# Turning a tile's probabilities half a step later in a software-pipelined attention, with a fifth values buffer

## The diff under test

The first tile's probabilities of unit u-3 are turned in the middle of step u in place of its start. The second tile's are turned at the start of the next step. The product with the values moves to that next step, ahead of the second turn of query and key, and the projection of the same unit stays at the end of that step. ScalarE's and VectorE's lists follow. Since unit e's values are now read in step e+4, in which unit e+4's values are written, the ring has five buffers in place of four; the fifth is carved from free space in the arena. GpSimd's list is as it was.

```diff
+def v_slot(e):
+    return e % U0 % 5
@@ buffers
-        ra, rb, qkh, qkl, smx, pth, ptl, ench, encl = carve(arena,
+        ra, rb, qkh, qkl, smx, pth, ptl, ench, encl, vh5, vl5 = carve(arena,
...
+        v_hi = [vh0[:, z] for z in range(4)] + [vh5.rearrange("p (t h) -> p t h", t=TT)]
+        v_lo = [vl0[:, z] for z in range(4)] + [vl5.rearrange("p (t h) -> p t h", t=TT)]
@@ TensorE
                 def at0(u, lo=0):
-                    if lo <= u - 3 < lo + U0:
-                        p_turn(u - 3, 0)
+                    if lo <= u - 4 < lo + U0:
+                        p_turn(u - 4, 1)
                     if lo <= u - 2 < lo + U0:
                         scores(u - 2)
                     if lo <= u - 1 < lo + U0:
                         qk_turn(u - 1, 0)
                     if lo < u < lo + U0:
                         qkv(u, 0)
+                    if lo <= u - 4 < lo + U0:
+                        encode(u - 4)
                     if lo <= u - 1 < lo + U0:
                         qk_turn(u - 1, 1)
                     if lo <= u - 3 < lo + U0:
-                        p_turn(u - 3, 1)
+                        p_turn(u - 3, 0)
                     if lo < u < lo + U0:
                         qkv(u, 1)
                     if lo <= u - 4 < lo + U0:
                         project(u - 4)
                     for item in MID_AT0.get(u, []):
                         stage(item)
-                    if lo <= u - 3 < lo + U0:
-                        encode(u - 3)
@@ ScalarE
                         key_norm(u - 1, 0)
-                    if lo <= u - 3 < lo + U0:
-                        p_hi(u - 3, 0)
+                    if lo <= u - 4 < lo + U0:
+                        p_hi(u - 4, 1)
...
                         stats(u, 0)
-                    if lo <= u - 3 < lo + U0:
-                        p_hi(u - 3, 1)
+                    if lo <= u - 4 < lo + U0:
+                        enc_high(u - 4)
                     if lo <= u - 1 < lo + U0:
                         qk_hi(u - 1, 1)
+                    if lo <= u - 3 < lo + U0:
+                        p_hi(u - 3, 0)
                     if lo <= u - 2 < lo + U0:
                         exps(u - 2, 0)
@@ VectorE
                 def at0(u, lo=0):
+                    if lo <= u - 4 < lo + U0:
+                        p_lo(u - 4, 1)
                     if lo <= u - 1 < lo + U0:
                         qk_lo(u - 1, 0)
-                    if lo <= u - 3 < lo + U0:
-                        p_lo(u - 3, 0)
                     if lo <= u - 2 < lo + U0:
                         mask_max(u - 2)
                     if lo < u < lo + U0:
                         rope_products(u, 0)
-                    if lo <= u - 3 < lo + U0:
-                        p_lo(u - 3, 1)
+                    if lo <= u - 4 < lo + U0:
+                        enc_low(u - 4)
                     if lo <= u - 1 < lo + U0:
                         qk_lo(u - 1, 1)
+                    if lo <= u - 3 < lo + U0:
+                        p_lo(u - 3, 0)
                     if lo <= u - 2 < lo + U0:
                         invert_sums(u - 2, 0)
```

More of the change, by code:

```diff
@@ L227, in carve @@
             return found
-        ra, rb, qkh, qkl, smx, pth, ptl, ench, encl = carve(arena,
+        ra, rb, qkh, qkl, smx, pth, ptl, ench, encl, vh5, vl5 = carve(arena,
             [(768, F32), (768, F32), (768, F16), (768, F16), (2 * 768, F32), (384, F16), (384, F16),
-             (256, F16), (256, F16)])
+             (256, F16), (256, F16), (128, F16), (128, F16)])
+        v_hi = [vh0[:, z] for z in range(4)] + [vh5.rearrange("p (t h) -> p t h", t=TT)]
+        v_lo = [vl0[:, z] for z in range(4)] + [vl5.rearrange("p (t h) -> p t h", t=TT)]
         ra = ra.rearrange("p (t k h) -> p t k h", t=TT, k=3)
@@ L829, in encode @@
                         wait(gu_read, 0)
-                    v = e % 4
-                    mm3(bank[6][:, 0:T], (vh0[:, v, 0, :], vl0[:, v, 0, :]),
+                    vh, vl = v_hi[v_slot(e)], v_lo[v_slot(e)]
+                    mm3(bank[6][:, 0:T], (vh[:, 0, :], vl[:, 0, :]),
                         (pth[:, 0:2, :], ptl[:, 0:2, :]), True, True)
-                    mm3(bank[6][:, T:2 * T], (vh0[:, v, 0, :], vl0[:, v, 0, :]),
+                    mm3(bank[6][:, T:2 * T], (vh[:, 0, :], vl[:, 0, :]),
                         (pth[:, 2:4, :], ptl[:, 2:4, :]), True, False)
-                    last = mm3(bank[6][:, T:2 * T], (vh0[:, v, 1, :], vl0[:, v, 1, :]),
+                    last = mm3(bank[6][:, T:2 * T], (vh[:, 1, :], vl[:, 1, :]),
                                (pth[:, 4:6, :], ptl[:, 4:6, :]), False, True)
@@ L1140, in stats @@
                     wait(qkv_mm, 2 * e + t + 1)
-                    nc.scalar.activation(vh0[:, e % 4, t, :], bank[t][:, 3 * P:4 * P], ACT.Copy, scale=1.0 / WS)
+                    nc.scalar.activation(v_hi[v_slot(e)][:, t, :], bank[t][:, 3 * P:4 * P], ACT.Copy, scale=1.0 / WS)
                     for k in range(3):
@@ L1176, in p1_hi, with enc_high @@
                         nc.scalar.activation(p1h[:, y, a:b], p1[:, y, a:b], ACT.Copy).then_inc(at_hi.handle, 1)
+                def enc_high(e):
+                    wait(enc_mm, e + 1)
+                    nc.scalar.activation(ench[:, :, :, :].rearrange("p t k n -> p (t k n)"), bank[6][:, :],
+                                         ACT.Copy).then_inc(enc_hi.handle, 1)
                 def at0(u, lo=0):
@@ L1198, in at0 @@
                         exps(u - 2, 1)
-                    for mid in MID_AT0.get(u, []):
-                        stage(mid)
-                    if lo <= u - 3 < lo + U0:
-                        wait(enc_mm, u - 2)
-                        nc.scalar.activation(ench[:, :, :, :].rearrange("p t k n -> p (t k n)"), bank[6][:, :],
-                                             ACT.Copy).then_inc(enc_hi.handle, 1)
+                    for item in MID_AT0.get(u, []):
+                        stage(item)
                 def stage(item):
@@ L1396, in rope_products @@
                     wait(qkv_act, 2 * e + t + 1)
-                    nc.vector.scalar_tensor_tensor(out=vl0[:, e % 4, t, :], in0=bank[t][:, 3 * P:4 * P],
-                                                   scalar=1.0 / WS, in1=vh0[:, e % 4, t, :],
+                    nc.vector.scalar_tensor_tensor(out=v_lo[v_slot(e)][:, t, :], in0=bank[t][:, 3 * P:4 * P],
+                                                   scalar=1.0 / WS, in1=v_hi[v_slot(e)][:, t, :],
                                                    op0=ALU.mult, op1=ALU.subtract)
@@ L1431, in invert_sums, with enc_low @@
                         .then_inc(p_recip.handle, 1)
+                def enc_low(e):
+                    wait(enc_hi, e + 1)
+                    nc.vector.tensor_tensor(encl[:, :, :, :].rearrange("p t k n -> p (t k n)"), bank[6][:, :],
+                                            ench[:, :, :, :].rearrange("p t k n -> p (t k n)"),
+                                            ALU.subtract).then_inc(enc_lo.handle, 1)
                 def at0(u, lo=0):
+                    if lo <= u - 4 < lo + U0:
+                        p_lo(u - 4, 1)
                     if lo <= u - 1 < lo + U0:
                         qk_lo(u - 1, 0)
-                    if lo <= u - 3 < lo + U0:
-                        p_lo(u - 3, 0)
                     if lo <= u - 2 < lo + U0:
@@ L1453, in at0 @@
                         invert_sums(u - 2, 1)
[L1454 to L1458, removed]
                 def weighed(v):
```

## The program it belongs to

```python
q = jnp.einsum('btd,ndh->btnh', x, q_kernel)
kv = jnp.einsum('bsd,ckdh->cbskh', x, kv_kernel)
k, v = (kv[0], kv[1])
q = apply_rope(rms_norm(q, q_norm_scale), positions)
k = apply_rope(rms_norm(k, k_norm_scale), positions)
mask = (j <= i) & (i - j < WINDOW)
logits = jnp.einsum('btkgh,bskh->bkgts', qg * ATTN_SCALE, k)
logits = jnp.where(mask[None, None, None], logits, jnp.finfo(logits.dtype).min)
probs = jax.nn.softmax(logits, axis=-1)
enc = jnp.einsum('bkgts,bskh->btkgh', probs, v).reshape(B, T, N, H)
return jnp.einsum('btnh,nhd->btd', enc, out_kernel)
```

## The kernel as it stood

| | |
|---|---|
| time, median of 3 runs | 2851.96 us (2850.18 to 2858.47) |
| profiled execution, its own time | 2855.7 us |
| its span in the profile | 2853.6 us |
| PE busy | 2435.1 us (85%) |
| DVE busy | 2223.3 us (78%) |
| ACT busy | 1657.1 us (58%) |
| POOL busy | 1522.1 us (53%) |
| L792 PE (probabilities turned) | 136.5 us busy, 105.9 us idle before it |
| L1286 POOL (probabilities normalised) | 396.8 us busy, 97.3 us idle before it |

### Its profile

The page is one execution under the profiler, slowest core; times in us unless marked ns, Lnnn a source line. Parts: engine busy times, 40 slices in busy tenths (PEclk is TensorE's granted clock), DMA queues, the critical chain, the costliest instruction groups (busy, mean ns, idle before and its releaser), DMA issues.

```text
span 2853.6 us, 71711 instructions
## 1 busy us (share of the span) xinstructions
PE 2435.1 (85%) x22617; PEld 1818.8 (64%) x22617; DVE 2223.3 (78%) x5896; ACT 1657.1 (58%) x5029; POOL 1522.1 (53%) x1932
## 2 busy tenths in 40 slices
PE   3698888888888988989889898898888888888987
PEld 2367665676655856667666676667665676655866
DVE  7787787878778796877878768787787877778686
ACT  3684457745477364863658545684457735477364
POOL 2583347834487244852458524684347833487244
PEclk7899999999999999999999999999999999999999
DMA  6100100001000100001000010000100001000110
GB/s 234 71 5 8 47 6 17 5 15 43 5 14 5 31 28 17 1 9 31 24 17 5 5 36 19 17 5 5 48 7 17 5 9 50 6 13 5 29 30 9
DMA packets 60843, 68.08 MB, mean 24 GB/s; under 512 B 6505, under 2 KB 53226, under 8 KB 60043
## 3 DMA queue, kind: packets, MB, share of 16 engines
q1 hardware_dynamic: 60430, 63.07, 7.1%
HBM read 46.20 MB, written 16.85 MB: 22 GB/s over the span
## 4 chain that ended last, share of the span: by engine, by line
PE 46%; DVE 21%; issue 13%; POOL 9%; ACT 6%; DVEq 1%; POOLq 0%; ACTq 0%
PE banks L734 11%; PE banks L736 11%; PE banks L735 11%; POOL arena L1286 5%; DVE small L1504 3%; PE banks L792 2%; ACT arena L1160 2%; PE banks L991 2%; ACT arena L1143 2%; POOL arena L1302 1%; DVE hf L1379 1%; PE banks L748 1%; DVE arena L1390 1%; DVE arena L1415 1%; DVE xs L1380 1%
## 5 line engine op out<-in xcount | busy, mean ns | idle before, releaser
L1344 POOL TENSOR_TENSOR farena<-farena 128x256 f16<-128x256 f32 x352 | 240.0, 685 | 497.5 <-ACT farena L1231 497.5
L1286 POOL TENSOR_SCALAR arena<-arena,small 128x128 f32<-128x128 f32 (+1 forms) x516 | 396.8, 780 | 97.3 <-DVE small L1430 97.2
L1335 POOL TENSOR_TENSOR arena<-arena 128x1024 f16<-128x1024 f32 x128 | 273.5, 2136 | 310.0 <-ACT arena L1176 309.8
L735 PE MATMUL banks<-htl,whi 128*128 128x256 f16 x1536 | 427.9, 279 | 0.0
L736 PE MATMUL banks<-hth,wlo 128*128 128x256 f16 x1536 | 427.7, 278 | 0.0
L734 PE MATMUL banks<-hth,whi 128*128 128x256 f16 x1536 | 427.3, 278 | 0.0
L1222 ACT ACTIVATE farena<-banks 128x256 f32<-128x256 f32 x352 | 134.7, 383 | 315.8 <-PE banks L736 261.6
L1302 POOL TENSOR_TENSOR arena<-arena 128x384 f32<-128x384 f32 x262 | 262.3, 1001 | 45.2 <-DVE arena L1403 45.2
L1169 ACT ACTIVATE arena<-banks 128x1536 f32<-128x1536 f32 x128 | 185.6, 1450 | 168.1 <-PE banks L999 167.9
L1160 ACT ACTIVATE arena<-arena,small 128x128 f32<-128x128 f32 (+1 forms) x516 | 279.2, 554 | 0.0
L734 PE MATMUL banks<-whi,hth 128*128 128x512 f16 (+2 forms) x652 | 224.4, 351 | 29.1 <-PEq L585 29.1
(11 more groups left out here) (223 smaller groups left out, 8140.4 us busy)
## 6 DMA issues: line engine op xcount, KB each, us to landing
arena<-in_wall_dram SPq DMA_DIRECT2D x16, 730.0 KB, 6.3
gate<-gates_dram SPq DMA_DIRECT2D x32, 256.0 KB, 3.5
stacks<-vl SPq DMA_DIRECT2D x48, 128.0 KB, 2.9
qst<-stacks SPq DMA_DIRECT2D x128, 48.0 KB
kst<-stacks SPq DMA_DIRECT2D x128, 48.0 KB
xin<-in_x_dram SPq DMA_DIRECT2D x18, 256.0 KB, 2.7
stacks<-q1h SPq DMA_DIRECT2D x32, 128.0 KB, 2.4
out_dram<-xs SPq DMA_DIRECT2D x16, 256.0 KB, 2.6
```

Of the source, the lines that this page charges most:

```text
L735: nc.tensor.matmul(dst, lhs[0], rhs[1], start=False, stop=False, skip_group_check=skip)
L1286: nc.gpsimd.tensor_scalar(a, a, ri0[:, y, 2 * t + k:2 * t + k + 1], None, ALU.mult).then_inc(p_norm.handle, 1)
L1335: nc.gpsimd.tensor_tensor(p1l[:, y, 0:1024], p1[:, y, 0:1024], p1h[:, y, 0:1024], ALU.subtract).then_inc(lo_pool.handle, 1)
L1344: nc.gpsimd.tensor_tensor(fl[:, z, :], fa[:, (n - 1) % 3, :], fh[:, z, :], ALU.subtract)\
```

## Forecast, written ahead of the run

No engine was taken as full; a ring of waits through GpSimd's normalisation and the first tile's turn set the 8.29 us step. Terms -36, +16 and -6 us gave -26 us: 2826 us, range 2785 to 2856.

## Measured

The edit hardly moved the run time (-0.25%).

| | before | changed |
|---|---|---|
| time, median | 2852.19 us (14 runs) | 2846.90 us (14 runs) |
| ratio to before, 95% interval | | 0.9975 (0.9964 to 0.9986) |
| profiled span | 2853.6 us | 2845.8 us |
| idle of POOL before the normalisation (L1286, now L1297) | 97.3 us | 72.2 us |

The change made the kernel 0.25% faster: 5.3 us, where 26 us had been forecast. The direction was right and the size a fifth. The two profiled executions lie 7.8 us apart.

The account below looks back on a forecast made before the run.

Parts of the forecast that it names:

- TensorE's waits for GpSimd go: Layer 0's attention, steady steps: moving both turns half a step behind their normalisation removes both waits; second tile's wait 0.61 us.
- 7.95 us a step: Layer 0's attention: estimated step after the change, 0.35 us less, over some 13 full steps of 8 pairs: -36 us.
- feared to start the normalisation later: Layer 0's steady steps: inversion of the sums stands behind two more VectorE operations, so nearly full GpSimd starts normalisation later.
- The ring closes through the first tile's turn: Layer 0's steady steps: the 8.29 us chain goes through GpSimd's first-tile normalisation and that tile's turn, which opens PE's step.
- The first steps get lighter, -6 us: First steps of each pair in layer 0's attention: they get a little lighter, -6 us in all.
- About 2 us a pair for the bare end, +16 us: Steps 18 and 19 of each pair: two more pairs of bare split waits, less those that go; +16 us.
- The strongest way to the other side: Layer 0: ring closes through VectorE and GpSimd, steps stay 8.29 us or rise 0.1, tail costs 3 a pair: 2886 us; slower 0.15.

## Review

### Why the forecast had the sign right and the size wrong

**What was forecast.** -26 us, in three terms: shorter plain steps, lighter first steps of a pair, and bare waits at its end. Measured were -5.3 us, ratio 0.9975 (0.9964 to 0.9986).

**Main cause.** Two large terms cancel. The late order shortens units 3 to 15 of a pair from 106.3 to 100.5 us (-46 us over 8 pairs) and lengthens the end of a pair, from unit 15 to the third feed-forward gate, from 32.2 to 37.7 us (+44 us). With the late order kept for units 0 to 13 and the old order for the last two units, the kernel took 2811.2 us, ratio 0.985 (0.983 to 0.987), so without the last two units the change is worth some 44 us, and with them late about 36 of these are given back. The mirror, the old order with only the last two units late, was 55 us slower than before.

**"TensorE's waits for GpSimd go": right.** TensorE's idle time ahead of all turns of probabilities fell from 105.9 to 5.1 us. The wait had been read as 0.61 us a step in a longer step; in plain steps it was 0.41 to 0.45 us, and 0.35 us came back ahead of the projection. That alone would be too little, but many gaps are too short to be listed as idle: from start to start of the products TensorE lost 1.13 us a plain step before and 0.53 us after. "7.95 us a step" was too cautious: a plain step takes 7.71 us, 0.58 less than 8.29. GpSimd, which was feared to start the normalisation later, stood idle before it for 72.2 us in place of 97.3. Not all steps gain alike: those with layer norm or routing work in them change by +0.1 to -1.1 us. The term was -36 us and measured -46.

**"The ring closes through the first tile's turn": not shown.** The trace had put that turn on the chain of waits. But with only this turn moved to the middle of the step, the kernel took 3122.5 us and the step 10.18 us, because both turns use one PSUM bank and VectorE's subtraction of the first stood behind its rope products, so that the second waited 2.26 us. The Trainium skill ("PSUM — Partial Sum Buffer", "PSUM bank collisions raise a hardware error") has the rule to guard PSUM by bank and quadrant, not by address. The kernel's wait obeys it; as the two turns share columns as well, this case would need the wait by address too, and no run here tells the two apart. Both turns and the product moved together gained the 0.58 us; how that divides among them is not shown.

**"The first steps get lighter, -6 us": right.** The way into a pair is 3.4 us shorter over 7 pairs, and the first pair reaches unit 3 another 3.0 us earlier.

**"About 2 us a pair for the bare end, +16 us": the step that failed.** The kind of loss was right, its size was not: it measured +5.5 us a pair, +44 us. Two things were left out of that term.

- The number of waits. Two pairs of waits were counted in steps 18 and 19, and set off against all that go. But the pipeline empties from step 15 on: TensorE waits 0.64, 1.13, 0.87, 1.78 and 1.20 us in steps 15 to 17 as well, and then 1.72, 1.20, 1.74 and 1.41 us. In the sum it waited 11.7 us behind unit 15, against 7.8 us before: 3.9 us a pair, not 2. No single wait is longer than before (at most 1.78 us against 2.24); there are more of them.
- The clock. A wait costs again behind it. At the end of a pair the granted clock fell to 1.2 GHz for 45.4 us in sum over the 8 pairs, against 13.3 us before. With useless products put into the waits it never fell there, and the end of a pair took 35.3 us in place of 37.7 although each product came no sooner: 19 us over the run. Before the change, this stretch took 31.6 us in the pairs without a fall (31.9 in one of them). So of the 5.5 us, 35.3 - 31.6 = 3.7 are waits, and 2.4 less the 0.6 of before are clock. The Trainium skill ("TensorE: Matmul & The Clock Gate", "Terms") puts the penalty of throttled time at that time times (1 - K/N), K/N being the granted share of the clock, so half of it at 1.2 GHz; an estimate by that page for the 45.4 us is 23 us, and the run with the filled waits gives 19.

**The strongest way to the other side** had been that steps stay at 8.29 us while the end costs 3 us a pair. Steps did fall; the end cost nearly twice that, and took nearly all the gain. That the sign still came out right owes something to luck: the gain of the steps was underrated too, by 10 us, and without these the change would have come out no faster.

### To carry to other kernels

Moving a stage one step later in a software pipeline is paid at every drain, and at the latency of the moved stage, not at its work. So look at each step from the first that gets no new work to the last, and in each add up the waits between producer, split and consumer, since little other work stands between them. The steady order and the order of the last units can differ: here two units with the old order made a change of 0.25% one of 1.5%. A short wait in a thin stretch has to be priced with the clock that follows it. And where two stages share a PSUM bank, moving one towards the other can lay bare the read-out between them: here 2.26 us a step.

### What was not expected of the hardware

- TensorE's clock fell to 1.2 GHz in every one of the 8 tails of the changed kernel (granted clock 0.91 or 0.95 over them), though not always at the same place, and no wait in them is longer than 1.78 us. In the kernel before, with fewer waits, the longest of 2.24 to 2.53 us, it fell in 3 tails of 8.
- 63 useless products a pair (12 and 9 in each of three steps, 0.11 us each) made the kernel 25 us faster.
